# Filler tokens outside an expert's last two tiles, counts of the late tiles in PSUM, and the last batch's pieces laid out anew between the early tiles

## What was changed

Fillers for an expert's last tile are drawn from three groups of 128 tokens instead of two, and tokens that stand in either of the expert's last two tiles are left out; the line that made the last tile's scatter a full stop is dropped. Two small vectors of the late counts (`te`, `jump`) move from SBUF to PSUM. The pieces of the last batch get new places between the early tiles.

```diff
@@ -31,6 +31,7 @@
 EARLY = ((B - 1) * 2 * T - E * (P - 1) + P - 1) // P
 LCOLS = TCOLS - EARLY
 LATE_LOOP = EARLY + 2
+PAD_TILES = 3
 assert (TILES - EARLY - 2) % AHEAD == 0
 EW = 16
 LT = NTOK // P
@@ -201,17 +202,17 @@
         assert at[0] <= products_at
         at[0] = stage_at
         yo = [carve([D]) for _ in range(2)]
-        pad_slot = carve([2 * E, P], f16)
-        pad_is, pad_code = carve([E, LCOLS]), carve([2 * E, LCOLS], f16)
+        pad_slot = carve([PAD_TILES * E, P], f16)
+        pad_is, pad_code = carve([E, LCOLS]), carve([PAD_TILES * E, LCOLS], f16)
         at[0] = products_at
         table16, sel16 = carve([P], f16), carve([LCOLS], f16)
-        pad_keep16 = carve([2 * E], f16)
...
@@ -259,6 +260,7 @@
         p12, rank = pvec(2 * NT), pvec(NT, E)
         ranked, weighed = pvec(2 * NT, E), pvec(2 * NT, E)
         weight = pvec(NT, E)
+        te, jump = pvec(E), pvec(E)
         pos = vec(2 * NT)
         q, tile_of, slot_of = (pvec(2 * NT) for _ in range(3))
         mi = sb("mi", [P, NT, E], u32)
@@ -669,7 +671,11 @@
 
             place_steps = [0]
 
-            def b_weights(b):
+            def b_totals(b):
+                ps = full(dve, b, ("tot", 0))
+                read(b, nc.vector.tensor_copy(tot16[:, :], ps[0:BE, 0:P]), ("tot", 0))
+
+            def b_weights(b, totals=True):
 
                 n = place_steps
                 n[0] = 0
@@ -687,8 +693,8 @@
                 step(nc.vector.tensor_scalar(den, ex[:, :], 1.0, None, ALU.add))
                 after()
                 step(nc.vector.reciprocal(p12[:, 0:NT], den))
-                ps = full(dve, b, ("tot", 0))
-                read(b, nc.vector.tensor_copy(tot16[:, :], ps[0:BE, 0:P]), ("tot", 0))
+                if totals:
+                    b_totals(b)
                 after()
                 step(nc.vector.tensor_tensor(p12[:, NT:2 * NT], ex[:, :], p12[:, 0:NT], ALU.mult))
                 after()
@@ -903,7 +909,6 @@
                                                     ALU.is_ge, ALU.mult))
                 step(nc.vector.memset(begins[:, 0:1], 1.0))
                 step(nc.vector.tensor_tensor(begins[:, 1:LCOLS], cnt[:, 1:LCOLS], cnt[:, 0:LCOLS - 1], ALU.is_gt))
-                step(nc.vector.tensor_tensor(begins[:, 0:LCOLS - 1], begins[:, 0:LCOLS - 1], begins[:, 1:LCOLS], ALU.max))
                 turns_of_tiles(EARLY, LCOLS)
 
             def pads_kept():
@@ -911,11 +916,12 @@
                 step(nc.vector.tensor_scalar(full_e, taken_n[:, :], 1.0 / P, -127.5 / 256, ALU.mult, ALU.add))
                 step(nc.vector.tensor_scalar(full_e, full_e, MAGIC, MAGIC, ALU.add, ALU.subtract))
                 step(nc.vector.scalar_tensor_tensor(over_e, full_e, -float(P), taken_n[:, :], ALU.mult, ALU.add))
-                step(nc.vector.tensor_scalar(base_e, full_e, float(P), None, ALU.mult))
-                step(nc.vector.tensor_tensor(at_least, rank[:, 0:2, :], base_e.unsqueeze(1).to_broadcast([P, 2, E]),
-                                             ALU.is_ge))
+                step(nc.vector.tensor_scalar(base_e, full_e, float(P), -float(P), ALU.mult, ALU.add))
+                step(nc.vector.tensor_tensor(at_least, rank[:, 0:PAD_TILES, :],
+                                             base_e.unsqueeze(1).to_broadcast([P, PAD_TILES, E]), ALU.is_ge))
                 step(nc.vector.tensor_tensor(in_last, at_least,
-                                             mask16[:, 0:2 * E].rearrange("p (a b) -> p a b", a=2), ALU.mult))
+                                             mask16[:, 0:PAD_TILES * E].rearrange("p (a b) -> p a b", a=PAD_TILES),
+                                             ALU.mult))
                 nc.vector.tensor_scalar(pad_keep16, flat(in_last), -1.0, 1.0, ALU.mult, ALU.add).then_inc(pad_kept, 1)
 
             def pads_coded():
...
@@ -923,15 +929,16 @@
                 step(nc.vector.tensor_tensor(last_e, last_e, incl, ALU.mult))
                 step(nc.vector.tensor_tensor(pad_is, tiles1[:, 0:LCOLS].unsqueeze(1).to_broadcast([P, E, LCOLS]),
                                              last_e.unsqueeze(2).to_broadcast([P, E, LCOLS]), ALU.is_equal))
-                for i in range(2):
+                for i in range(PAD_TILES):
                     nc.vector.tensor_tensor(pad_code[:, i * E:(i + 1) * E, :], pad_is,
                                             tok_code[:, i:i + 1].unsqueeze(2).to_broadcast([P, E, LCOLS]),
                                             ALU.mult).then_inc(pad_ready, 1)
 
             def pads_ranked():
                 dve.wait_ge(pad_prefix, 1)
-                step(nc.vector.tensor_tensor(pad_at, bank[LIST_BANK][:, 160:160 + 2 * E].rearrange("p (a b) -> p a b", a=2),
-                                             over_e.unsqueeze(1).to_broadcast([P, 2, E]), ALU.add))
+                step(nc.vector.tensor_tensor(pad_at, bank[LIST_BANK][:, 160:160 + PAD_TILES * E]
+                                             .rearrange("p (a b) -> p a b", a=PAD_TILES),
+                                             over_e.unsqueeze(1).to_broadcast([P, PAD_TILES, E]), ALU.add))
                 step(nc.vector.scalar_tensor_tensor(pad_at, in_last, 1024.0, pad_at, ALU.mult, ALU.add))
 
             def pads_placed(which):
...
@@ -969,25 +976,26 @@
             def last_batch_within(g):
 
                 if g == 4:
-                    b_stats(L, range(3, 4))
+                    b_stats(L, range(0, 2))
+                if g == 8:
+                    b_totals(L)
                 if g == 9:
                     late_counts()
-                if g == 10:
-                    late_columns()
 
             def last_batch_after(g):
 
-                if g == 1:
+                if g == 0:
+                    b_dscale(L)
+                if g == 2:
                     b_out(L, range(0, 2))
-                if g == 2:
+                if g == 3:
                     b_out(L, range(2, 4))
-                if g == 3:
-                    b_stats(L, range(0, 3))
-                if g == 6:
+                if g == 4:
+                    b_stats(L, range(2, 4))
+                if g == 7:
                     b_top(L)
-                if g == 7:
-                    b_weights(L)
                 if g == 8:
+                    b_weights(L, totals=False)
                     b_ranks(L)
                 if g == 9:
                     hot_slots(0)
@@ -996,6 +1004,7 @@
                     hot_slots(1)
                     hot_codes(1)
                 if g == 11:
+                    late_columns()
                     late_table()
                 if g == 12:
                     late_lists()
@@ -1006,7 +1015,7 @@
                     pads_coded()
                     pads_ranked()
                 if g == 15:
-                    pads_placed(range(4))
+                    pads_placed(range(PAD_TILES * E // NT))
                 if g == 16:
                     pads_listed()
 
@@ -1029,11 +1038,10 @@
             b_s(L)
             dve.wait_ge(r_tables, 1)
             x_to_sbuf(0, 0)
+            x_to_sbuf(1, 1)
             b_scale(L)
-            x_to_sbuf(1, 1)
             h_tile(0, 0)
             quantize(L, ab, aiv, asc_done, aq_done)
-            b_dscale(L)
             tiles(dve, tile)
 
 
...
@@ -1101,11 +1109,11 @@
                 read(b, nc.scalar.activation(lg.rearrange("p i e -> p (i e)"), ps[:, 0:BE], ACT.Copy, scale=1.0 / XS),
                      ("l", 0))
 
-            def b_quantized(b, f):
+            def b_quantized_a(b):
                 for c in range(CF):
                     quantized(b, ("aq", c), aqT[:, c, :])
-                if f is not None:
-                    quantize(b, d_in, div, dsc_done, dq_done)
+
+            def b_quantized_d(b):
                 for c in range(CF):
                     quantized(b, ("dq", c), dqT[:, c, :])
 
...
@@ -1163,22 +1173,25 @@
             def last_batch_within(g):
 
                 if g == 5:
+                    normalize(L, x_res, x2, rstd2, bias2, rstd2_done, x2_done, range(0, 2))
+                if g == 6:
+                    b_turned(L, range(0, 2))
+                if g == 7:
+                    b_turned(L, range(2, 4))
+
+            def last_batch_after(g):
+
+                if g == 0:
+                    b_quantized_a(L)
+                    quantize(L, d_in, div, dsc_done, dq_done)
+                if g == 1:
+                    b_quantized_d(L)
+                if g == 5:
                     normalize(L, x_res, x2, rstd2, bias2, rstd2_done, x2_done, range(2, 4))
-                if g == 6:
-                    b_turned(L, range(2, 4))
-
-            def last_batch_after(g):
-
-                if g == 0:
-                    b_quantized(L, None)
-                if g == 4:
-                    normalize(L, x_res, x2, rstd2, bias2, rstd2_done, x2_done, range(0, 2))
-                if g == 5:
-                    b_turned(L, range(0, 2))
-                if g == 6:
+                if g == 7:
```

(88 more changed lines are left out.)

## The computation

```python
def _smooth_quant_linear(x, w):
    amax_x = jnp.max(jnp.abs(x), axis=0)
    amax_w = jnp.max(jnp.abs(w), axis=0)
    s = jnp.sqrt(jnp.maximum(amax_x, EPS) / jnp.maximum(amax_w, EPS))
    xs, ws = x / s, w * s
    x_scale = jnp.max(jnp.abs(xs), axis=-1, keepdims=True) / 127
    w_scale = jnp.max(jnp.abs(ws), axis=-1, keepdims=True) / 127
    return jnp.round(xs / x_scale) @ jnp.round(ws / w_scale).T * x_scale * w_scale.T

def _expert_forward(xe, guw, dw):
    gate, up = jnp.split(_smooth_quant_linear(xe, guw), 2, axis=-1)
    return _smooth_quant_linear(silu(gate) * up, dw)

def _L0_ffn_ref(x, w_router, w1, w3, w2):          # xt: 2048 tokens x 512
    top_vals, top_idx = jax.lax.top_k(xt @ w_router, 2)
    probs = jax.nn.softmax(top_vals, axis=1)
    w = zeros((N, 8)).at[arange(N)[:, None], top_idx].add(probs)
    h = silu(einsum('nc,ecf->enf', xt, w1)) * einsum('nc,ecf->enf', xt, w3)
    return einsum('enc,ne->nc', einsum('enf,efc->enc', h, w2), w)

x = x + tanh(g_xattn) * vmap(_expert_forward)(layernorm(x), fside, ctx)   # x: (4, 512, 512)
x = x + tanh(g_ffn) * _L0_ffn_ref(layernorm(x), w_router, w1, w3, w2)
```

## Where the time went without the edit

| what | value |
|---|---|
| time, median of 3 runs | 441.19 us (440.77 to 441.35) |
| profiled execution: its own time | 442.03 us |
| profiled execution: span of the trace | 440.2 us |
| granted TensorE clock, mean over the span | 0.88 of full speed |
| PE busy | 327.1 us (74%), 2039 instructions |
| VectorE (DVE) busy | 270.9 us (62%), 809 instructions |
| GpSimd (POOL) busy | 254.4 us (58%), 226 instructions |
| ScalarE (ACT) busy | 212.4 us (48%), 356 instructions |
| share of the chain that ended last | PE 25%, DMA 14%, DVE 10% |

### Its profile

One profiled execution on the slowest core, in us unless ns is written; L12 is line 12 of the kernel. 1 busy time (PEld: TensorE's weight loads), 2 busy tenths in 40 slices (PEclk: granted clock), 3 DMA queues, 4 the chain that ended last, 5 costly groups with the idle time before them and its releaser, 6 DMA issues.

```text
span 440.2 us, 7436 instructions
## 1 busy us (share of the span) xinstructions
PE 327.1 (74%) x2039; PEld 204.1 (46%) x2048; DVE 270.9 (62%) x809; ACT 212.4 (48%) x356; POOL 254.4 (58%) x226
## 2 busy tenths in 40 slices
PE   0547638874777576747799997799999989889940
PEld 0525535664456354536455563355555444444420
DVE  3694998979987999585537447757543433334310
ACT  2776679975997779700432542222233222223220
POOL 1592579777887887637148648255444444455430
PEclk9957887968597959856999999899999999999985
DMA  8747434668267504223136555556555555575661
GB/s 265 239 152 250 169 99 144 192 215 264 82 193 250 195 27 164 98 99 98 26 56 162 123 99 110 135 97 102 103 100 94 97 96 95 96 123 90 102 74 24
DMA packets 33256, 57.21 MB, mean 130 GB/s; under 512 B 2956, under 2 KB 13452, under 8 KB 33228
## 3 DMA queue, kind: packets, MB, share of 16 engines
q0 software_dynamic: 8736, 20.77, 27.0%
q1 hardware_dynamic: 24492, 36.09, 24.6%
HBM read 38.11 MB, written 18.75 MB: 129 GB/s over the span
## 4 chain that ended last, share of the span: by engine, by line
PE 25%; DMA 14%; DVE 10%; issue 8%; ACT 4%; POOL 2%; DVEq 1%; POOLq 1%; ACTq 0%
DMA out<-arena 13%; PE bank L1520 6%; PE bank L1521 5%; PE bank L1526 5%; PE bank L1514 2%; ACT arena L1076 2%; PE bank L1406 2%; ACT arena L1070 1%; DVE bank L460 1%; POOL out L1370 1%; PE bank L1651 1%; PE bank L1413 1%; PE bank L1549 1%; DMA arena<-rows,arena 1%; PE bank L1396 1%
## 5 line engine op out<-in xcount | busy, mean ns | idle before, releaser
L1370 POOL DMA_INDIRECT out<-arena x39 | 61.8, 1584 | 98.8 <-DMA out<-arena 54.6
L1406 PE MATMUL bank<-consts,arena 128*128 128x128 f32 x384 | 69.5, 337 | 35.4 <-ACT arena L1076 13.8
L1406 PEld LDWEIGHTS bank<-consts,arena 128*128 128x128 f32 x384 | 55.5, 172 | 47.9 <-issue 26.6
L1520 PE MATMUL bank<-w,arena 128*128 x156 | 60.0, 385 | 11.2 <-DVE arena L952 7.2
L1521 PE MATMUL bank<-w,arena 128*128 x156 | 60.1, 385 | 0.0
L952 DVE COPY arena<-bank 128x512 int32<-128x512 int32 x39 | 27.0, 691 | 36.9 <-PE bank L1514 34.0
L966 DVE COPY arena<-bank 128x256 int32<-128x256 int32 x39 | 16.5, 422 | 51.8 <-PE bank L1549 51.7
L1159 ACT ACTIVATE arena<-bank 128x256 f32<-128x256 f32 x39 | 14.9, 383 | 66.1 <-PE bank L1526 65.8
L1349 POOL DMA_INDIRECT arena<-rows,arena x39 | 39.3, 1008 | 11.2 <-issue 9.0
L1161 ACT ACTIVATE arena<-arena 128x256 f16<-128x256 f32 x39 | 16.2, 416 | 55.1 <-DVE arena L959 55.1
L1526 PE MATMUL bank<-w,arena 128*128 x156 | 40.1, 379 | 0.0
(11 more groups left out here) (188 smaller groups left out, 673.2 us busy)
## 6 DMA issues: line engine op xcount, KB each, us to landing
arena<-in_L_ffn_w SPq DMA_DIRECT2D x24, 512.0 KB, 4.2
arena<-in_x SPq DMA_DIRECT2D x7, 1024.0 KB, 5.5
rows<-arena SPq DMA_DIRECT2D x4, 1056.0 KB, 4.4
arena<-in_fside_BxS2xS SPq DMA_DIRECT2D x4, 1024.0 KB, 6.3
out<-arena SPq DMA_DIRECT2D x4, 1024.0 KB, 6.4
arena<-in_ctx SPq DMA_DIRECT2D x4, 512.0 KB, 3.4
arena<-in_x SPq DMA_DIRECT2D x4, 256.0 KB, 3.1
arena<-rows,arena POOLq DMA_INDIRECT x39, 4.3
```

The source lines that it names most:

```text
L1370: pool.indirect_dma_start(out_rows, bass.IndirectOffsetOnAxis(list_s[:, g:g + 1], 0), yo[s], None, compute_op=ALU.add).then_inc(scattered[ ...
L1406: ins = nc.tensor.transpose(ps[:, i * P:(i + 1) * P], src[:, i, c * P:(c + 1) * P], ident)
L1520: nc.tensor.matmul(ps, lhs(0, c), rhs(c, 0), start=c == 0, stop=False)
```

## Expected

TensorE was taken to set the early pace unless VectorE's copy is late, and scatters the late pace. Gains add: 441.2 - 8 (early) - 8 (late) = 425 us, forecast as 425.0, between 418.5 and 431.5.

## Timing with the edit

New time over old: 0.962, so faster.

The changed kernel takes 423.64 us (median of four runs, 422.91 to 426.94), the kernel before 441.17 us (median of four, 440.77 to 441.35). The ratio is 0.962, with a 95% interval of 0.957 to 0.967: 17.5 us less. The profiled execution took 426.94 us, the longest of the four, and its span is 425.1 us; a second profiled execution of the same kernel, shown among the experiments, has a span of 421.2 us.

What follows compares the result with a forecast made beforehand.

Steps and rivals of the forecast that it cites:

- the early term: Early tiles: about 5 us from the late counts and about 5 from pieces and search, less 2 of cost: 8 us.
- the late one: Late tiles: without the stops of experts' last tiles, 19 tiles at about 4.6 us each give back 8 us.
- Late tiles: Tiles 19 to 38: scatters 5.03 us apart on average would come 4.4 to 4.6 apart, TensorE nearly setting the pace.
- The late counts: Early tiles: 3.17 us operation takes 0.2 with its result in PSUM; shorter wait and 1.9 us of slow matmuls give about 5.
- The pieces and the column search: Early tiles: splitting the quantized pieces over two tiles and moving the column search behind a copy gives about 5 us.
- The fillers' cost: Early tiles: six filler operations of 0.62 us instead of four, and the search beside the table, cost back 2 us.
- The way to slower: Scatter pairs take 11.2 us, fuller gaps starve TensorE twice more (6 us each), only 8 return: about 445 us; slower, chance 0.03.

## Review

### Why the prediction was right in its sum and wrong in its parts

**The main cause.** The time fell because the last late tile of each expert no longer waits for the scatter before it. With only that line put back into the changed kernel the time rose from 423.64 to 436.62 us, from 0.962 to 0.986 of the kernel before as measured in each series, and the stretch from tile 17's scatter to tile 38's from 93.8 to 107.1 us; before the change it was 106.7 us. The forecast was 425 us, with 8 us from the early tiles and 8 us from the late ones. The measured shares, from a second profiled execution of the changed kernel (423.05 us), are about 4.5 us early (106.77 to 102.26 us from tile 0 to tile 17's scatter) and 12.8 us late (106.69 to 93.93 us). The sum came out by luck: the early term was too large by 3.5 us and the late one too small by 4.8 us, and the two errors nearly cancelled. The changed kernel's second execution also reaches VectorE's copy of tile 0's turned hidden rows 1.4 us earlier than the kernel before (213.37 and 214.79 us). That is not credited to the change, as this point varies as much between kernels that are nearly alike: it came at 212.91 and 214.96 us with two and with three vectors moved to PSUM in the kernel before.

**Late tiles, right mechanism, term too small.** The forecast said that TensorE would set the pace once every second scatter may follow without a stop. It does: from 322 to 400 us it is busy for all of the 78.00 us, against 72.18 before, at 4.56 us a tile. With the fillers and the dropped stops alone in the kernel before it is busy for all of these 78 us too. Before the change ScalarE waited 19.3 us, in 12 pieces from 330 to 420 us, for a scatter that still read the output buffer; now it has no such wait. The term failed where it set 4.6 us a tile against 5.03 us over 19 tiles, for 8 us. Scatters 19 to 38 now start 4.40 us apart on average, which is 11.9 us. The last tile has no gate-up beside it and follows 3.18 us behind the one before; and the scatters trail VectorE's copies of the turned hidden rows by 4.78 us at tile 19 but by 3.25 us at tile 38, so they catch up 1.5 us. The other 0.8 us are 4.56 us a tile instead of 4.6. The stop of tile 18 fell too and lay ahead of the stretch that was counted; from tile 17's scatter to tile 19's it is 10.2 us instead of 11.1, another 1 us.

**The late counts, half right.** The forecast was that with its result in PSUM an operation of 3.17 us would take 0.2 us, and that this would give back most of a 4.4 us wait of TensorE and 1.9 us of half clock behind it. The operation does take 0.16 us. But with the two vectors moved alone, the kernel before took 441.22 us against 443.23 (ratio 0.992 to 1.002), and TensorE's wait shrank only from 4.4 to 3.3 us: the hold by GpSimd's subtractions went on to the scan three operations later, 2.57 us. The forecast had looked at one operation and not at the next one with both inputs in SBUF. With the scan's input in PSUM too it took 0.17 us beside the same subtractions. The Trainium skill, page "SBUF — State Buffer", section "Who interferes with whom", states that a VectorE operation with two SBUF inputs contends with a GpSimd operation that reads SBUF, that one in a two-port mode, which `tensor_scalar` can enter, contends with GpSimd, and that one with at most one SBUF input outside those modes does not; the 3.17, 2.57 and 0.17 us agree. In the whole change the scan is held only 0.4 us (0.58 instead of 0.17), because the weights and ranks now stand ahead of the counts and these begin 1.7 us after the subtractions have begun (271.45 and 269.76 us). By this trace the place did what PSUM alone did not; no run has the new place without the two vectors in PSUM. Tiles 9 to 10 fell from 10.70 to 6.35 us, but the fuller gap ahead cost 1.7 us (tiles 5 to 9, second execution): 2.7 us net, where the forecast had about 5.

**The pieces and the column search, too large.** About 5 us were forecast for splitting the quantized pieces over two tiles and for moving the search behind a copy. Tiles 0 to 5 gave 2.35 us and tiles 10 to 13 1.2 us. TensorE's waits for the quantized pieces did fall, from 1.7 to 0.6 us.

**The fillers' cost, right in size by luck.** About 2 us were forecast for six filler operations instead of four and for the search beside the table. Tiles 13 to 17 took 2.6 us more: TensorE waits 1.1 us for the fillers, and its clock is then granted at half for most of the next gate-up, which the term did not contain. With only the stops put back the wait was the same, no half clock followed, and these tiles took 1.2 us more (21.90 us against 20.74). With the fillers and stops of before and the rest of the change they took 20.95 us. The search's own tiles, 10 to 13, became faster. The four terms add up to 3.6 us between the copies of tiles 0 and 17; the other 0.9 us of the early 4.5 come from tile 17's scatter, which follows its copy by 3.70 us instead of 4.58.

**The way to slower.** The forecast's way to a slower kernel needed overlapping scatters that land so late that a pair takes 11.2 us, and two more starved gaps. The longest landing in the late tiles of the changed kernel was 6.0 us, against a median of 4.9, and the pair around it took 10.0 us; the next three pairs took 9.0 to 9.2. No wait of TensorE in the early tiles exceeds 1.6 us.

**What stays open.** Which executions lose a stretch to half clock behind the router was not settled: the first profiled execution of the changed kernel did, the second did not, with the same instructions. The first had waited 1.1 us for a gathered tile 8 us ahead of the router, but with only the stops put back the same half clock came without such a wait. That the first execution's 426.94 us come from the half clock (1.7 us) and that wait (1.3 us) is read from the two traces; the other timed runs, 422.91 to 424.30 us, have no trace.

### What to carry to other kernels

Where a chain of accumulating scatters alternates between those that must wait and those that need not, look for waits whose reason can be taken away in the data: eight waits fell here because filler rows were chosen so that they cannot meet the tile before. The Trainium skill, page "DMA: Bandwidth & Descriptors", section "Rules for kernel authors", asks to wait for an earlier accumulating DMA on the same bytes. The first tiles' stops stay for that reason; no run here shows a lost addition. Before you move one held operation, follow the whole run of operations behind it, since the hold passes to the next that needs the same thing; and read a stage's gain from its own end points, because a right sum can stand on two wrong parts.

### What the runs showed of the hardware that was not expected

- A hold between VectorE and GpSimd moves with the operands: 3.17 us for a `tensor_scalar` on 8 columns from SBUF to SBUF, 2.57 us for a scan with two SBUF inputs, 0.16 us for the first with its result in PSUM and 0.17 us for the second with one input there. The first operation is recorded as started at 270.01 us, 0.30 us ahead of the first of the two GpSimd operations with which it ends (273.18 and 273.14 us). GpSimd's record shows a scatter being issued up to 270.84 us, so which of the two engines was first is not settled.
- The router's 32 matmuls with 8 columns (3.7 us) were followed by TensorE's half clock (0.53 of full speed on average over 3.6 us) in the first profiled execution of the changed kernel, and by full clock (1.00) in the second and in the kernel before. Over all eight profiled executions of this case, half clock followed them in three.
